# Expert 0's weight scales by TensorE, its last norm in the expert stage, and attention weights loaded ahead of x

## The chip, the core and the metric

One NeuronCore of a Trainium2 runs the whole kernel in one launch. The metric is the device time of one execution in microseconds (us). TensorE multiplies, VectorE and GpSimd do elementwise work and reductions, ScalarE does activations and scaled copies, and SyncE issues the transfers.

## What is computed

A block of a diffusion transformer: a norm with modulation, causal attention, a residual, a second norm with modulation, and then eight dense gated experts whose results are added.

```python
mod = (_silu(L0_c) @ L0_wmod).reshape(L0_c.shape[0], 6, 1, -1)
sa, ca, ga, sb, cb, gb = (mod[:, 0], mod[:, 1], mod[:, 2], mod[:, 3], mod[:, 4], mod[:, 5])
ga = (2 * (ga >= 0) - 1) * jnp.maximum(jnp.abs(ga), 0.25)
gb = (2 * (gb >= 0) - 1) * jnp.maximum(jnp.abs(gb), 0.25)
h = _layernorm(x, axis=-1) * (1 + ca) + sa
x = x + ga * _L0_attn_ref(h, L0_attn_wqkv, L0_attn_wo)
h = _layernorm(x, axis=-1) * (1 + cb) + sb
x = x + gb * _L0_ffn_ref(h, L0_ffn_Wg, L0_ffn_Wu, L0_ffn_Wd)
```

x has 8 batches of 512 tokens and 256 channels; attention has 16 heads of 64; each expert computes (silu(x Wg) * (x Wu)) Wd with 1024 hidden channels, for every token.

## The kernel before

**Numbers.** Every matmul of weight is made of three passes in float16 (`three_passes`, L77 to L82): each operand is split into a high half and a low half, hi·hi, hi·lo and lo·hi are added in PSUM. To split, a tensor is scaled by a power of two that comes from its largest magnitude: a maximum per partition, a maximum over partitions, a few one-column operations, then a scaled copy to float16 (high) and a subtraction (low). Each weight tensor goes through that once.

**The opening** (L244 to L466). SyncE loads the modulation weights, x in eight transfers, the attention weights `wqkv` and `wo`, and two tables. VectorE takes the statistics of all 32 tiles of x (L376, L379) and the maxima of the weights (L394, L397). GpSimd raises the variances to the power -0.5 (L292) and takes the maximum over partitions (L295). The scales follow on VectorE (L402 to L432), then the normalised tiles (`normalised`, L439), TensorE's transposes (L358), ScalarE's modulation and high half (L326, L330) and VectorE's low half (`halves`, L448), batch after batch. ScalarE makes the high halves of `wqkv` and `wo` (L310, L313), GpSimd the low halves of `wqkv` (L299, L301) and VectorE those of `wo` (L459). All engines meet at the block's end.

**The attention stage** (L471 to L1164) is written out head by head, and every engine has a list of its own in program order. At a head's turn TensorE does the next head's scores, this head's transposed scores and the context of the head before; VectorE takes row maxima and finishes the context of two heads before; ScalarE takes exponents and the high half of the probabilities; GpSimd takes the low half (L1113). In the last three heads of the last batch the scales of expert 0's three weights are made as well: `scale_expert` (L895) on VectorE takes four maxima of 512 columns (L151), waits for the maximum over partitions that `reduce_amax` (L191) takes on GpSimd, and does five one-column operations. After the last head come its output product (`last_output`), the residual and the last batch's second norm (`gated`, `residual`, `statistics`, `deviations`, `normalise`, transposes, `modulated_hi`, `modulated_lo`), and expert 0's halves (L1104 on ScalarE, L909 on VectorE). All engines meet again.

**The expert stage** (L1171 to L1443). A tile is one batch of one expert: eight chunks of 128 hidden channels, each with two products up (`up`), an activation on ScalarE (L1296), three VectorE operations (`middle`, L1325 to L1330) and a product down (`down`) two chunks later. The order is a loop over pairs of experts. GpSimd splits the next expert's weights meanwhile, after it has zeroed the sum `acc` (L1439).

## Time and profile before

| | |
|---|---|
| median of 3 runs | 3072.36 us (3071.56 to 3072.47) |
| the profiled execution's own time | 3071.63 us |
| its span, first to last instruction | 3069.8 us |
| busy: TensorE, VectorE, ScalarE, GpSimd | 94%, 61%, 31%, 31% of the span |
| TensorE's mean granted clock | 0.979 of full speed |
| the chain that ended last | 65% matmuls of L80, L81 and L82 |

The span is an average over three stages with different limits: the opening up to 87.5 us, the attention stage up to 1060.6 us, the expert stage for the rest. Rows are read by stage. A time that follows "idle before" is what the engine waited just ahead of that row, with the one that ended the wait. A row with a count merges instructions that follow one another. Of TensorE's clock 1.00 in a window is the higher level, 2.4 GHz; the lower is 1.2 GHz.

### The profile page before, as it was taken

Reading aid. Unit: us, or ns where it says so; the run is one execution under the profiler, and the core shown is the slowest. Engines: PE = TensorE matmul, PEld = TensorE weight load, DVE = VectorE, ACT = ScalarE, POOL = GpSimd, SP = SyncE. Lnnn points to the kernel's source line nnn. Section 1 sums busy time; section 2 is a strip of 40 time slices with the busy share of each in tenths; the row PEclk is TensorE's granted clock in tenths of the full one; section 3 lists DMA queues with packets and bytes.
Section 4 is the critical chain, followed back from the end, with each engine's and each line's share of the span. In section 5 each row is a group of like instructions: output and inputs, shape, how many; then the busy total and the mean of one; then the engine's idle time right before and its main releaser. Section 6 shows DMA issues by size and latency. Waiting matters only on the chain.

```text
span 3069.8 us, 50674 instructions
## 1 busy us (share of the span) xinstructions
PE 2888.3 (94%) x20112; PEld 1593.7 (52%) x20112; DVE 1874.0 (61%) x3396; ACT 955.3 (31%) x1455; POOL 947.2 (31%) x708
## 2 busy tenths in 40 slices
PE   3799999999997499999999999999999999999999
PEld 2467777767766344444444444444444444444444
DVE  7666666666665366556556656556655655665655
ACT  2465566566565211111111111111111111111112
POOL 3377677767775211111102201101111110210120
PEclk8899999999999699999999999999999999999999
DMA  3333343234333110100100100010010010010002
GB/s 137 101 111 92 98 118 110 84 111 118 98 103 113 68 36 0 42 1 0 42 1 0 41 1 0 0 43 1 0 41 1 0 42 1 0 41 1 0 0 96
DMA packets 93183, 145.12 MB, mean 47 GB/s; under 512 B 6352, under 2 KB 54480, under 8 KB 92880
## 3 DMA queue, kind: packets, MB, share of 16 engines
q1 hardware_dynamic: 93008, 142.64, 15.1%
q8 instruction: 128, 2.10, 0.3%
q14 instruction: 47, 0.39, 0.0%
HBM read 100.67 MB, written 41.94 MB: 46 GB/s over the span
## 4 chain that ended last, share of the span: by engine, by line
PE 65%; issue 0%; DVE 0%; DVEq 0%; ACT 0%; ACTq 0%
PE bank L80 22%; PE bank L82 22%; PE bank L81 22%; DVE x_all L1412 0%; PE bank L1288 0%; DVEq L1195 0%; ACT yT L1315 0%; DVE acc L1338 0%; DVEq L1407 0%; DVEq L1412 0%; ACT silu_t L1300 0%; ACTq L1305 0%; DVEq L1409 0%; ACT L1298 0%; ACTq L1315 0%
## 5 line engine op out<-in xcount | busy, mean ns | idle before, releaser
L1296 ACT ACTIVATE silu_t<-bank,g_unscale 128x512 f32<-128x512 f32 x512 | 352.1, 688 | 1635.3 <-PE bank L82 1635.3
L1325 DVE SCALAR_TENSOR_TENSOR mid<-bank,mid_scale,silu_t 128x512 f32<-128x512 f32 x512 | 384.3, 751 | 772.1 <-PE bank L82 772.1
L1113 POOL TENSOR_TENSOR p_lo<-p,p_hi 128x1280 f16<-128x1280 f32 x128 | 340.7, 2661 | 204.7 <-ACT p_hi L1014 189.8
L80 PE MATMUL bank<-hT_hi,w_even 128*128 (+1 forms) x1024 | 388.9, 380 | 7.8 <-ACT silu_t L1300 7.6
L1330 DVE TENSOR_TENSOR mid_lo<-mid,mid_hi 128x512 f16<-128x512 f32 x512 | 384.0, 750 | 17.6
L81 PE MATMUL bank<-hT_lo,w_even 128*128 (+1 forms) x1024 | 388.9, 380 | 0.0
L82 PE MATMUL bank<-hT_hi,w_even 128*128 (+1 forms) x1024 | 388.9, 380 | 0.0
L80 PE MATMUL bank<-hT_hi,w_odd 128*128 (+1 forms) x1024 | 388.1, 379 | 0.0
L81 PE MATMUL bank<-hT_lo,w_odd 128*128 (+1 forms) x1024 | 388.1, 379 | 0.0
L82 PE MATMUL bank<-hT_hi,w_odd 128*128 (+1 forms) x1024 | 388.1, 379 | 0.0
L1328 DVE CAST mid_hi<-mid 128x512 f16<-128x512 f32 x512 | 261.4, 511 | 17.6
L193 POOL TENSOR_TENSOR spare_e<-neg_half 128x2 f32<-128x2 f32 x24 | 4.7, 194 | 830.9 <-DVE w_amax L151 830.9
L816 DVE TENSOR_REDUCE row_max<-bank 128x1 f32<-128x128 f32 (+3 forms) x512 | 227.5, 484 | 36.2 <-PE bank L665 30.6
L1007 ACT ACTIVATE p<-bank,logit_scale 128x384 f32<-128x384 f32 (+1 forms) x384 | 208.7, 615 | 113.8 <-PE bank L687 111.0
L80 PE MATMUL bank<-mid_hi,w_even 128*128 128x512 f16 x512 | 194.0, 379 | 0.0
L81 PE MATMUL bank<-mid_lo,w_even 128*128 128x512 f16 x512 | 194.0, 379 | 0.0
L82 PE MATMUL bank<-mid_hi,w_even 128*128 128x512 f16 x512 | 194.0, 379 | 0.0
L80 PE MATMUL bank<-mid_hi,w_odd 128*128 128x512 f16 x512 | 194.0, 379 | 0.0
L81 PE MATMUL bank<-mid_lo,w_odd 128*128 128x512 f16 x512 | 194.0, 379 | 0.0
L82 PE MATMUL bank<-mid_hi,w_odd 128*128 128x512 f16 x512 | 194.0, 379 | 0.0
L662 PE MATMUL bank<-w_even 128*128 128x128 f16 (+3 forms) x512 | 136.3, 305 | 43.9 <-DVE ctx_lo L859 19.3
L80 PEld LDWEIGHTS bank<-hT_hi,w_even 128*128 128x128 f16 x1024 | 100.4, 98 | 130.0 <-issue 9.9
(190 smaller groups left out, 5050.9 us busy)
## 6 DMA issues: line engine op xcount, KB each, us to landing
rows<-qk_split SPq DMA_DIRECT2D x64, 512.0 KB, 3.4
w_even<-rows SPq DMA_DIRECT2D x128, 256.0 KB, 4.3
w_even<-rows SPq DMA_DIRECT2D x128, 128.0 KB, 2.6
w_f<-wg SPq DMA_DIRECT2D x10, 1024.0 KB, 5.0
w_f<-wu SPq DMA_DIRECT2D x10, 1024.0 KB, 7.2
w_f<-wd SPq DMA_DIRECT2D x10, 1024.0 KB, 9.6
x_all<-x SPq DMA_DIRECT2D x8, 512.0 KB, 9.0
x_t<-x SPq DMA_DIRECT2D x8, 512.0 KB, 5.9
```

Of the source, the lines that this page charges most:

```text
L80: nc.tensor.matmul(out, s[0], m[0], start=first, stop=False)
L81: nc.tensor.matmul(out, s[0], m[1], start=False, stop=False)
L82: return nc.tensor.matmul(out, s[1], m[0], start=False, stop=last)
L193: nc.gpsimd.tensor_tensor(spare, neg_half[:, 0:2], neg_half[:, 0:2], ALU.add)
L662: nc.tensor.matmul(to, q_stack[:, par, i, 0, qt * P:(qt + 1) * P], k_stack[:, par, i, 0:(qt + 1) * P], start=True, stop=False)
L816: nc.vector.tensor_reduce(row_max[:, h % 2, qt:qt + 1], row_scores(qt), AX.X, ALU.max).then_inc(max_done, 1)
L1007: nc.scalar.activation(p32[:, h % 2, to:to + w], bank[bk][:, 0:w], ACT.Exp, scale=logit_scale[:]).then_inc(exp_done, 1)
L1113: nc.gpsimd.tensor_tensor(p_lo[:, h % 2, :], p32[:, h % 2, :], p_hi[:, h % 2, :], ALU.subtract).then_inc(p_lo_done, 1)
L1296: nc.scalar.activation(silu_t[:, j % RING], g_bank[j % 2][:], ACT.Silu, scale=g_unscale[:, p:p + 1]).then_inc(silu_done, 1)
L1325: nc.vector.scalar_tensor_tensor(mid32[:, j % 2], u_bank[j % 2][:], mid_scale[:, p:p + 1], silu_t[:, j % RING], ALU.mult, ALU.mult).then_i ...
L1328: nc.vector.tensor_copy(mid_hi[:, j % RING], mid32[:, j % 2]).then_inc(mhi_done, 1)
L1330: nc.vector.tensor_tensor(mid_lo[:, j % RING], mid32[:, j % 2], mid_hi[:, j % RING], ALU.subtract).then_inc(mlo_done, 1)
```

## The change

The **opening**: `wqkv` is loaded in two halves of 3072 columns, with `wo`, ahead of x. VectorE takes the weights' maxima first, then the statistics of two batches, and those of the other six after the first low half of `wqkv`; GpSimd's power is cut into 8 and 24 columns. Both low halves of `wqkv` move from GpSimd to VectorE (`weights_lo`). Batches 0 and 1 are normalised, transposed and modulated before the gates and the other scales.

The **end of attention**: expert 0's maxima are one reduction for each weight (`expert_tops`), at heads 13 and 14. TensorE transposes the three columns, VectorE reduces and rounds the three values (`expert_bounds`), a small product spreads them over partitions, and VectorE makes all three scales at once (`expert_scales`). GpSimd's `reduce_amax` is gone there. The last output goes to banks 6 and 7 and stays in them.

The **expert stage**: the last batch's residual and second norm are done beside expert 0's first two tiles: `gate_last_rows`, `residual_last` and `statistics_last` on VectorE, the power on GpSimd ahead of the zeroing of `acc`, `normalise_last`, `modulate_last` and `last_hi` on ScalarE, `turn_last` (eight transposes) on TensorE, `last_lo` on VectorE. The first two experts are written out ahead of the loop.

```diff
+                    for k in range(KC):
+                        sp.dma_start(wq(wqkv_f, k), wq(wqkv, k)).then_inc(wq_in[k], 16)
+                    sp.dma_start(wo_f[:].rearrange("p (c n) -> p c n", n=C),
+                                 wo.rearrange("(c p) n -> p c n", p=P)).then_inc(wo_in, 16)
                     for b in range(B):
...
-                                     x.rearrange("(n p) c -> p n c", p=P)[:, b * TT:(b + 1) * TT, :]).then_inc(x_in[b // 4], 16)
-                    sp.dma_start(wqkv_f[:], wqkv).then_inc(p_w_in, 16)
-                    sp.dma_start(wo_f[:].rearrange("p (c n) -> p c n", n=C),
-                                 wo.rearrange("(c p) n -> p c n", p=P)).then_inc(wo_in, 16)
+                                     x.rearrange("(n p) c -> p n c", p=P)[:, b * TT:(b + 1) * TT, :]).then_inc(x_in[b // EARLY > 0], 16)
...
                     pool.wait_ge(var_done, 1)
-                    nc.gpsimd.tensor_tensor(rstd[:], var_eps[:], neg_half[:], ALU.pow).then_inc(rstd_done, 1)
-                    pool.wait_ge(p_amax_done, 6)
+                    nc.gpsimd.tensor_tensor(rstd[:, early], var_eps[:, early], neg_half[:, early], ALU.pow).then_inc(rstd_done, 1)
+                    pool.wait_ge(p_amax_done, 7)
                     nc.gpsimd.partition_all_reduce(amax_all[:], amax[:], P, bass.bass_isa.ReduceOp.max).then_inc(p_amax_reduced, 1)
-                    pool.wait_ge(p_alpha_done, 1)
-                    pool.wait_ge(wq_hi_done, 1)
...
+                    pool.wait_ge(var_done, 2)
+                    nc.gpsimd.tensor_tensor(rstd[:, rest], var_eps[:, rest], neg_half[:, rest], ALU.pow).then_inc(rstd_done, 1)
...
+                    weights_hi(0)
+                    modulated(0)
+                    modulated(1)
+                    weights_hi(1)
+                    output_hi()
+                    gates_out()
+                    for b in range(2, B):
+                        modulated(b)
...
+                    turned(0)
+                    turned(1)
...
+                    def deviations(first, last):
+                        dve.wait_ge(bn_done, first * TT + last * TT)
+                        for t in range(first * TT, last * TT):
+                            nc.vector.bn_aggr(mean_var[:, t, :], stats[:, t, :]).then_inc(bn_done, 1)
+                        dve.wait_ge(bn_done, 2 * last * TT)
+                        tiles = slice(first * TT, last * TT)
+                        nc.vector.tensor_scalar(var_eps[:, tiles], mean_var[:, tiles, 1], EPS, None, ALU.add).then_inc(var_done, 1)
+                    for k in range(KC):
+                        dve.wait_ge(wq_in[k], 16)
+                        nc.vector.tensor_reduce(amax[:, 6 * k:6 * k + 1], wq(wqkv_f, k), AX.X, ALU.max,
...
+                    def weights_lo(k):
+                        dve.wait_ge(wq_hi_done, k + 1)
+                        nc.vector.scalar_tensor_tensor(wq(wqkv_lo, k), wq(wqkv_f, k), alpha[:, 2:3], wq(wqkv_hi, k),
+                                                       ALU.mult, ALU.subtract)
...
+                    weights_lo(0)
+                    statistics(range(EARLY, B))
+                    deviations(EARLY, B)
+                    halves(0, 0)
+                    halves(1, 1)
+                    weights_lo(1)
                     dve.wait_ge(wo_hi_done, 1)
                     nc.vector.scalar_tensor_tensor(flat(wo_lo[:]), wo_f[:], alpha[:, 3:4], flat(wo_hi[:]),
                                                    ALU.mult, ALU.subtract)
...
+                    dve.wait_ge(rstd_done, 2)
+                    normalised(2, 0)
+                    normalised(3, 1)
+                    for b in range(4, B):
+                        halves(b - 2, b % 2)
+                        normalised(b, b % 2)
+                    for b in (B - 2, B - 1):
+                        halves(b, b % 2)
...
+                            if last and h == H - 1:
+                                pe.wait_ge(amax_done, 3)
+                                pe.wait_ge(pair_free, turn(B, 0))
+                                nc.tensor.transpose(bank[6][0:3, 0:P], w_top[:], ident32[:]).then_inc(top_full, 1)
                             if not first or h >= 1:
                                 context(*earlier(b, h, 1))
+                            if last and h == H - 1:
+                                pe.wait_ge(top_done, 1)
+                                nc.tensor.matmul(bank[7][:, 0:3], top_one[0:3, :].to_broadcast([3, P]), top_diag[:],
+                                                 start=True, stop=True).then_inc(amax_reduced, 3)
...
+                    def expert_tops(which):
+                        for i in which:
+                            last = nc.vector.tensor_reduce(w_top[:, i:i + 1], w_f[:, i, :], AX.X, ALU.max, apply_absolute_value=True)
+                        return last
...
+                    def expert_bounds():
+                        dve.wait_ge(top_full, 1)
+                        nc.vector.tensor_reduce(top[:], bank[6][0:3, 0:P], AX.X, ALU.max).then_inc(bound_done, 2)
+                        dve.wait_ge(bound_done, 2)
+                        nc.vector.tensor_scalar(top[:], top[:], TINY, None, ALU.max).then_inc(bound_done, 2)
+                        dve.wait_ge(bound_done, 4)
+                        nc.vector.tensor_scalar(top[:].bitcast(I32), top[:].bitcast(I32), EXPONENT, None, ALU.bitwise_and).then_inc(bound_done, 2)
+                        dve.wait_ge(bound_done, 6)
+                        nc.vector.tensor_scalar(top_diag[:], ident32[0:3, 0:3], top[:], None, ALU.mult).then_inc(top_done, 1)
...
+                    def expert_scales():
+                        dve.wait_ge(amax_reduced, 3)
+                        nc.vector.tensor_copy(w_pow2[:, 0, :], bank[7][:, 0:3]).then_inc(pow_done, 3)
+                        dve.wait_ge(pow_done, 3)
+                        nc.vector.reciprocal(w_ipow2[:, 0, :], w_pow2[:, 0, :]).then_inc(ipow_done, 3)
+                        dve.wait_ge(ipow_done, 3)
+                        nc.vector.tensor_tensor(w_alpha[:], w_ipow2[:, 0, :], w_step[:], ALU.mult).then_inc(alpha_done, 3)
...
-                                scale_expert(h - (H - 3))
+                                expert_tops((0, 1))
+                            if last and h == H - 2:
+                                expert_tops((2,)).then_inc(amax_done, 3)
                             if last and h == H - 1:
-                                derive_first(dve, 0, 3)
-                                derive_second(dve, 0, 0)
+                                expert_bounds()
...
                     heads(B - 1, range(H), False, True)
+                    finish_context(B - 1, H - 2)
+                    expert_scales()
                     context_lo(B - 1, H - 3)
-                    finish_context(B - 1, H - 2)
                     finish_context(B - 1, H - 1)
+                    derive_first(dve, 0, 3)
+                    derive_second(dve, 0, 0)
+                    weights_lo(0)
                     context_lo(B - 1, H - 1)
-                    for half in range(2):
-                        gated(B - 1, half, turn(B, half), [z[:, 0:C] for z in last_banks[2 * half:2 * half + 2]])
-                        residual(B - 1, half, turn(B, half))
-                    statistics(B - 1)
-                    weights_lo(0)
                     weights_lo(1)
                     weights_lo(2)
-                    modulated_lo(B - 1)
...
                     context_hi(B - 1, H - 3)
-                    context_hi(B - 1, H - 1)
...
-                    for i in range(3):
-                        if i == 1:
-                            normalise(B - 1)
-                        act.wait_ge(alpha_done, i + 1)
-                        nc.scalar.activation(w_even[:, 0, i, :], w_f[:, i, :], ACT.Copy, scale=w_alpha[:, i:i + 1]).then_inc(w_hi_done, 1)
-                    modulated_hi(B - 1, turn(B, 2), rope_no(B - 1, G - 1, K) + 1)
-                    shifted_hi(B - 1, turn(B, 2))
+                    weights_hi(0)
+                    weights_hi(1)
+                    context_hi(B - 1, H - 1)
+                    weights_hi(2)
...
-                            if last and h >= H - 3:
-                                reduce_amax(pool, h - (H - 3), spare32[:])
...
+                    sp.wait_ge(x1_done, 2)
+                    sp.dma_start(x1_v[:, LAST * TT:, :], x1_t[:]).then_inc(x1_stored, 16)
+                    sp.wait_ge(x1_stored, 16)
                     sp.dma_start(x1_all[:], x1_v).then_inc(x1_in, 16)
...
+                    def turn_last():
+                        pe.wait_ge(x1_xhat, 1)
+                        pe.wait_ge(x1_gated, 1)
+                        for k in range(KC):
+                            for tt in range(TT):
+                                last = nc.tensor.transpose(y_bank[1][k][:, tt * P:(tt + 1) * P], xhat[:, tt, k * P:(k + 1) * P], ident32[:])
+                        last.then_inc(x1_turned, 1)
+                    def expert(p, e, first=False):
+                        if first:
+                            for j in range(LAG, FC):
+                                up(0, 0, 0, j)
+                                down(0, 0, 0, 0, j - LAG)
+                                if j == 5:
+                                    turn_last()
+                            cross(0, 0, 0, 0, 0, 0, 1)
+                            pe.wait_ge(x1_read, 1)
+                            tile(0, 0, 1, 1)
+                            cross(0, 0, 1, 1, 0, 0, 2)
...
+                        nc.scalar.activation(flat(hT_hi[:, LAST]), flat(h32), ACT.Copy).then_inc(x1_hi, 1)
+                    act.wait_ge(scal_done, 1)
+                    for j in range(FC):
+                        gates(0, chunk_no(0, 0, j), j)
+                        if j == 2:
+                            normalise_last()
+                        if j == 6:
+                            modulate_last()
+                        if j == 7:
...
+                    gate_last_rows()
+                    residual_last(0)
+                    middle(0, chunk_no(0, 0, 0), 0)
+                    residual_last(1)
+                    statistics_last()
+                    middle(0, chunk_no(0, 0, 1), 1)
+                    expert(0, 0, True)
...
+                    pool.wait_ge(x1_agg, 1)
+                    nc.gpsimd.tensor_tensor(var_eps[:, 0:TT], mean_var[:, 0:TT, 1], eps_rows[:], ALU.add).then_inc(x1_var, 1)
...
+                    nc.gpsimd.tensor_tensor(shift[:], shift[:], rstd[:, 0:TT], ALU.mult).then_inc(x1_shift, 1)
                     nc.gpsimd.memset(acc[:], 0.0).then_inc(acc_zero, 1)
                     with pool.Fori(0, E // 2) as ep:
...
```

**What moved, GpSimd, opening.** The rows from the power to the block's end, before, where ISA without operands stands for an instruction around the reduction over partitions:

```order
L292 TENSOR_TENSOR rstd<-var_eps,neg_half 128x32 [waits var_done,const_pool]
L295 ISA
L295 ISA amax_all<-amax 128x6 [waits amax_done]
L299 ISA
L299 TENSOR_SCALAR wqkv_f<-wqkv_f,alpha 128x6144 [waits wq_hi_done,alpha_done]
L301 TENSOR_TENSOR w_f<-wqkv_f,w_f 128x6144 [waits wq_scaled]
```

and of the change:

```order
L310 TENSOR_TENSOR rstd<-var_eps,neg_half 128x8 [waits var_done,const_pool]
L313 ISA
L313 ISA amax_all<-amax 128x7 [waits amax_done]
L316 ISA
L316 TENSOR_TENSOR rstd<-var_eps,neg_half 128x24 [waits var_done]
```

The two large operations on `wqkv_f` and `w_f` (its halves) are gone, and the power stands on both sides of the reduction.

**What moved, VectorE, opening.** The rows of the change behind the gates' last row, where before `wo_lo` (L459) and the loop of normalised tiles stood; `w_f` holds the halves of `wqkv`:

```order
L478 SCALAR_TENSOR_TENSOR w_f<-wqkv_f,alpha,w_f 128x3072 [waits wq_hi_done]
L406 BN_STATS stats<-x_all 128x6 [waits x_in_rest]
L406 BN_STATS stats<-x_all 128x6 x23
L411 BN_AGGR mean_var<-stats 128x2 [waits bn_done]
L411 BN_AGGR mean_var<-stats 128x2 x23
L414 TENSOR_SCALAR var_eps<-mean_var 128x24 [waits bn_done]
L474 TENSOR_TENSOR hT_lo<-h,hT_hi 128x1024 [waits hhi_done] x2
L478 SCALAR_TENSOR_TENSOR w_f<-wqkv_f,alpha,w_f 128x3072 [waits wq_hi_done]
L512 SCALAR_TENSOR_TENSOR wo_lo<-wo_f,alpha,wo_hi 128x2048 [waits wo_hi_done]
L465 TENSOR_SCALAR xhat_two<-x_all,mean_var,rstd 128x256 [waits tr_full,rstd_done]
```

The statistics of 24 tiles and two low halves stand ahead of the third batch's normalised tiles (L465).

**What moved, VectorE, end of attention.** Before, from head 13's last operations on:

```order
L893 TENSOR_TENSOR hT_lo<-rot_part,hT_hi 128x1024 [waits hhi_done2]
L151 TENSOR_REDUCE w_amax<-w_f 128x1 x4
L159 TENSOR_REDUCE w_bound<-w_amax_all 128x1 [waits e_amax_reduced]
L163 TENSOR_SCALAR w_bound<-w_bound 128x1 [waits e_bound_done]
L167 TENSOR_SCALAR w_pow<-w_bound 128x1 [waits e_bound_done]
L172 RECIPROCAL w_ipow<-w_pow 128x1 [waits e_pow_done]
L176 TENSOR_SCALAR w_alpha<-w_ipow,w_step 128x1 [waits e_ipow_done]
L859 TENSOR_TENSOR ctx_lo<-bank,ctx_hi 128x512 [waits ctx_part]
L816 TENSOR_REDUCE row_max<-bank 128x1 [waits s_full] x4
L848 RECIPROCAL inv_sum<-bank 128x4 [waits pv_full]
```

and of the change, from the same place:

```order
L946 TENSOR_TENSOR hT_lo<-rot_part,hT_hi 128x1024 [waits hhi_done2]
L951 TENSOR_REDUCE w_top<-w_f 128x1 [waits e_w_in]
L951 TENSOR_REDUCE w_top<-w_f 128x1
L913 TENSOR_TENSOR ctx_lo<-bank,ctx_hi 128x512 [waits ctx_part]
L870 TENSOR_REDUCE row_max<-bank 128x1 [waits s_full] x4
L902 RECIPROCAL inv_sum<-bank 128x4 [waits pv_full]
L906 TENSOR_TENSOR ctx_rows<-bank,inv_sum 128x4x64 [waits inv_done,ct_full]
L951 TENSOR_REDUCE w_top<-w_f 128x1
L902 RECIPROCAL inv_sum<-bank 128x4 [waits pv_full]
L906 TENSOR_TENSOR ctx_rows<-bank,inv_sum 128x4x64 [waits inv_done]
```

No row waits for GpSimd's maximum (`e_amax_reduced`) between the heads any more.

## Rows read from the trace of the kernel before

**Rows 1.** Stage windows: stretch, length, busy us (count) by engine, PEclk, DMA share, GB/s.

```profile
984.00:1062.50 78.50, 27.34 (x295) 23.04 (x296) 30.93 (x69) 19.50 (x25) 15.52 (x14) 0.65 0.03 8
...
1062.50:3069.80 2007.30, 1999.63 (x9280) 909.07 (x9280) 1193.75 (x1929) 362.32 (x528) 284.81 (x337) 1.00 0.05 19
```

**Rows 2.** Waits, 984 to 1062 us: waiter, awaited, total us, times, longest.

```profile
DVE w_bound L159 <- POOL w_amax_all L194: 28.4, 3, 12.1
...
PE bank L749 <- ACT xhat L1020: 10.3, 1, 10.3
```

**Rows 3.** The timeline, VectorE, attention's end: start us, us, what, count.

```profile
984.96 2.46 DVE L151 TENSOR_REDUCE w_amax<-w_f 128x1 f32<-128x512 f32 x4
...
994.82 0.68 DVE L859 TENSOR_TENSOR ctx_lo<-bank,ctx_hi 128x512 f16<-128x512 f32 x1
...
997.73 0.42 DVE L852 TENSOR_TENSOR ctx_rows<-bank,inv_sum 128x256 f32<-128x256 f32 x1
...
1046.88 2.32 DVE L909 SCALAR_TENSOR_TENSOR w_even<-w_f,w_alpha,w_even 128x2048 f16<-128x2048 f32 x1
...
1059.34 1.22 DVE L893 TENSOR_TENSOR hT_lo<-rot_part,hT_hi 128x1024 f16<-128x1024 f32 x1
```

**Rows 4.** The timeline, GpSimd, the same stretch.

```profile
993.50 0.39 POOL L194 PARTITION_ALL_REDUCE w_amax_all<-w_amax  x1 [5.82 <-issue]
...
1001.21 2.60 POOL L1113 TENSOR_TENSOR p_lo<-p,p_hi 128x1280 f16<-128x1280 f32 x1 [7.32 <-issue]
...
1060.84 6.92 POOL L1439 MEMSET acc<- 128x8192 f32 x1 [10.06 <-POOLq L570]
```

**Rows 5.** The timeline, ScalarE, the same stretch.

```profile
1003.47 1.27 ACT L1014 ACTIVATE p_hi<-p 128x1280 f16<-128x1280 f32 x1
```

**Rows 6.** The timeline, TensorE, the same stretch.

```profile
999.90 1.04 PE L682 MATMUL bank<-w_even 128*128 128x128 f16 x8
...
1030.86 0.41 PE L80 MATMUL bank<-wo_hi,ctx_hi 128*128 128x256 f16 x1
...
1036.10 0.60 PE L727 MATMUL bank<-ident,ctx_rows 128*128 128x128 f32 x4
...
1042.32 0.27 PE L82 MATMUL bank<-wo_hi,ctx_lo 128*128 128x256 f16 x1
```

**Rows 7.** The chain that ended last, expert stage's beginning: start us, us.

```profile
1063.07 0.43 PE bank L81
...
1066.48 0.22 PE bank L80
```

**Rows 8.** The timeline, VectorE, opening.

```profile
19.91 5.32 DVE L376 BATCH_NORM_STATS2 stats<-x_all 128x6 f32<-128x256 f32 x16 [0.67 <-DMA x_all<-x]
...
34.95 2.28 DVE L397 TENSOR_REDUCE amax<-wo_f 128x1 f32<-128x2048 f32 x1
...
39.38 0.46 DVE L402 TENSOR_SCALAR bound<-amax_all 128x1 f32<-128x1 f32 x2 [2.15 <-POOL amax_all L295]
...
45.65 7.69 DVE L443 TENSOR_SCALAR xhat_two<-x_all,mean_var,rstd 128x256 f32<-128x256 f32 x8 [0.17 <-DVE xhat_two L436]
...
53.25 13.97 DVE L459 SCALAR_TENSOR_TENSOR wo_lo<-wo_f,alpha,wo_hi 128x2048 f16<-128x2048 f32 x1
...
67.15 1.37 DVE L443 TENSOR_SCALAR xhat_two<-x_all,mean_var,rstd 128x256 f32 x4
...
86.27 1.23 DVE L452 TENSOR_TENSOR hT_lo<-h,hT_hi 128x1024 f16<-128x1024 f32 x1 [1.30 <-ACT hT_hi L330]
```

**Rows 9.** The timeline, GpSimd, opening.

```profile
27.86 5.48 POOL L292 TENSOR_TENSOR rstd<-var_eps,neg_half 128x32 f32<-128x32 f32 x1 [22.45 <-DVE var_eps L381]
...
38.95 0.40 POOL L295 PARTITION_ALL_REDUCE amax_all<-amax  x1 [5.61 <-issue]
...
53.26 11.81 POOL L301 TENSOR_TENSOR w_f<-wqkv_f,w_f 128x6144 f16<-128x6144 f32 x1
```

**Rows 10.** The timeline, TensorE, opening.

```profile
81.34 1.97 PE L358 MATMUL bank<-ident,xhat_two 128*128 128x128 f32 x8 [0.56 <-DVE xhat_two L443]
```

More of the change, by code:

```diff
@@ L788, in last_output @@
                     def last_output(half, chunks):
-                        for tt in (2 * half, 2 * half + 1):
-                            for c in chunks:
+                        for c in chunks:
+                            for tt in (2 * half, 2 * half + 1):
                                 rows = slice(tt * P, (tt + 1) * P)
                                 c_part = (ctx_hi[:, (B - 1) % 2, c, rows], ctx_lo[:, (B - 1) % 2, c, rows])
-                                last = three_passes(nc, last_banks[tt][:, 0:C], c_part,
-                                                    (wo_hi[:, c, :], wo_lo[:, c, :]), c == 0, c == CC - 1)
-                        return last
-                    pe.wait_ge(pair_free, turn(B, 0))
+                                three_passes(nc, pair[half][:, (tt % 2) * C:(tt % 2 + 1) * C], c_part,
+                                             (wo_hi[:, c, :], wo_lo[:, c, :]), c == 0 and tt % 2 == 0, c == CC - 1 and tt % 2 == 1)
                     context_columns(B - 1, H - 3, TT * H * B)
@@ L1270, in _ @@
                         up(0, 0, 0, j)
-                    with pe.Fori(0, E // 2 - 1) as ep:
+                    expert(0, 0, True)
+                    to_next_expert(0, 0)
+                    expert(1, 1)
+                    to_next_expert(1, 1)
+                    with pe.Fori(1, E // 2 - 1) as ep:
                         for p in range(2):
@@ L1350, in cross, with gate_last_rows, residual_last, statistics_last @@
                         collect(p, e, t, a)
-                    def expert(p, e):
-                        with dve.Fori(0, B // 2 - 1) as tp:
+                    def gate_last_rows():
+                        for tt in range(TT):
+                            last = nc.vector.tensor_tensor(xhat[:, tt, :], y_bank[1][tt // 2][:, (tt % 2) * C:(tt % 2 + 1) * C], gate_last[:], ALU.mult)
+                        last.then_inc(x1_gated, 1)
+                    def residual_last(half):
+                        tiles = slice(2 * half, 2 * half + 2)
+                        dve.wait_ge(x1_gated, 1)
+                        nc.vector.tensor_tensor(flat(x1_t[:, tiles, :]), flat(xhat[:, tiles, :]), flat(x1_t[:, tiles, :]),
+                                                ALU.add).then_inc(x1_done, 1)
+                        dve.wait_ge(x1_done, half + 1)
+                        for tt in (2 * half, 2 * half + 1):
+                            last = nc.vector.bn_stats(x1_stats[:, tt, :], x1_t[:, tt, :])
+                        last.then_inc(x1_bn, 1)
+                    def statistics_last():
+                        dve.wait_ge(x1_bn, 2)
+                        for tt in range(TT):
+                            last = nc.vector.bn_aggr(mean_var[:, tt, :], x1_stats[:, tt, :])
+                        last.then_inc(x1_agg, 1)
+                    def last_lo():
+                        dve.wait_ge(x1_hi, 1)
+                        nc.vector.tensor_tensor(flat(hT_lo[:, LAST]), flat(h32), flat(hT_hi[:, LAST]), ALU.subtract).then_inc(x1_lo, 1)
+                    def expert(p, e, first=False):
+                        def pair_of_tiles(tp, opening=False):
                             n = 3 * e + 3 + tp
@@ L1370, in odd @@
                                     invert_pow2(dve, 1 - p, tp, n)
+                                if opening and j == 4:
+                                    last_lo()
                                 if j == 6:
@@ L1378, in expert @@
                             cross(p, e, 2 * tp + 1, 1, p, e, 2 * tp + 2)
+                        if first:
+                            pair_of_tiles(0, True)
+                        with dve.Fori(1 if first else 0, B // 2 - 1) as tp:
+                            pair_of_tiles(tp)
                         def derive(j):
```

259 lines of the change are left out of this document (141 added, 118 removed).

## The prediction, made before the run

> **What bounds the kernel now.** I read the windows by stage first. From 1062.5 us to the end TensorE is busy 1999.6 of 2007.3 us at the full clock [rows 1]: nothing can be saved there without taking matmuls away, and the change takes none away. From 984 to 1062.5 us it is busy 27.3 of 78.5 us at 0.65 of the clock [rows 1]. The waits of that stretch say why: three times VectorE waits for GpSimd's maximum over partitions, 28.4 us in all, and later TensorE waits 10.3 us for the last batch's norm [rows 2]. The reduction itself shows 0.39 us; ahead of each stand 5.8 us, and behind it 7.3 us until the next `p_lo`, that the profile calls issue [rows 4]. So one trip to GpSimd and back costs it some 13 us, and `p_lo`, which TensorE needs for the next context, stands behind it. In the opening VectorE is the one to follow: 7.69 us for eight operations of which four take 1.37 elsewhere, and 13.97 us for one `wo_lo` [rows 8].
>
> **The end of attention.** The trip through GpSimd is replaced by reductions, a transpose and a small product. I follow the new order in the old times from 984.96 us, where the first maxima began [rows 3].
> - Two maxima of 2048 columns at 2.28 us each [rows 8]: 989.5. From `ctx_lo` to the end of `ctx_rows` took 994.82 to 998.15, 3.33 us with TensorE's scores inside [rows 3]: 992.9. The third maximum: 995.1, no wait in it.
> - TensorE started head 15's transposed scores 1.75 us after that `ctx_rows` end (999.90 against 998.15) [rows 3, 6]: now 994.6. The high half of its probabilities ended 4.84 us later, at 1004.74 [rows 5, 6]: now 999.5; `p_lo`, no longer behind a reduction, takes 2.60 us [rows 4]: 1002.1. The exchange of the maxima (a transpose behind the scores, four small VectorE operations, a small product behind the context, three more operations) I estimate to end near 1000.7, so it lies beside this.
> - The last context takes about 1.7 us as its like did: 1003.8. The output product ran from 1030.86 to 1042.59 [rows 6], 11.7 us, with the last transposes inside: 1015.5.
> - VectorE: those transposes ended 5.84 us after the product began [rows 6], now at 1009.6; a copy by ScalarE (0.6, estimate), `ctx_lo` 0.68 [rows 3], and two low halves of 2.32 us [rows 3] end at 1015.6. Both ends agree.
>
> The stage ended at 1060.56 [rows 3] and now at 1015.6: **44.9 us saved**. Here the residual, the norm, the transposes and the modulation are out of the way as well; they go beside expert 0. There TensorE pays eight transposes, 1.97 us at the lower level [rows 10], about **1.0 us** at the higher. Their input goes through VectorE (residual, statistics), GpSimd and ScalarE in some 13 us from the stage's first matmul; the transposes stand behind the sixth chunk, some 20 us in, so TensorE should not wait. VectorE's second `middle` comes about 1.3 us later, which the two chunks between `up` and `down` cover.
>
> The expert stage's first matmuls stood 0.43 us apart and later 0.22 [rows 7]: nine slow ones cost 1.9 us behind a pause of 20 us. The pause will be about 2 us behind 11.7 us of dense work, so I take the **1.9 us** as saved, with nothing as the other end.
>
> **The opening.** Loads first: 5632 KB (modulation weights, x) had landed at 19.91 [rows 8]. The same number of bytes is now modulation weights, `wqkv` and `wo`, so two batches of x land by 23.5 at the latest; I take 22.
> - Statistics of 8 tiles 2.67 us, and a quarter of the 2.63 us between the last statistics (25.23) and the power (27.86) [rows 8, 9]: 25.3. The power of 32 columns took 5.48 us [rows 9], so 8 take 1.4: 26.7. From the power's end at 33.34 to VectorE's first row behind the reduction at 39.38 are 6.04 us [rows 8, 9], though the maxima were done 2.15 us ahead: 32.8, against 39.38. So this part gains 6.6 us.
> - Then VectorE's list is longer than before. The scales to the first tile take 39.38 to 45.65, 6.27 us, one more operation 0.25, two batches of tiles 2.74 [rows 8]: 42.1. A low half of `wqkv`, 3072 columns at 2.32 us for 2048 [rows 3], 3.5: 45.5. Statistics of 24 tiles 8.0 and what follows them 2.0: 55.5. One `halves` 1.23 [rows 8], 56.7; another 1.23, a low half 3.5, `wo_lo` 2.3, the third batch's tiles 1.4.
> - GpSimd's power of 24 columns, 4.1 us by the same measure, starts in that place. What it does to VectorE no row shows: at one end nothing, at the other it holds VectorE's `halves` for all 4.1 us. The nearest rows are `wo_lo`, started 53.25 and ended 67.22, 2.1 us after GpSimd's 11.81 us subtraction had ended (65.07) [rows 8, 9]: same kind of operands, same kind of GpSimd instruction. So I take 4.1. The third batch's tiles end at 69.2.
> - From there a pair of batches turns in 1.23 + 1.37 + 1.97 + 2.96 us (`halves`, tiles, transposes, and 83.31 to 86.27 for ScalarE) [rows 8, 10], 7.5, since `halves` of one pair now stands ahead of the next pair's tiles. 69.2 + 1.97 + 2.96 + 2 x 7.5 + 2.5 for the last batch + 1.23 = 92.9, against 87.50 [rows 8]: **5.4 us lost**, or 1.3 without the hold.
>
> The Trainium skill, page "SBUF — State Buffer", section "Who interferes with whom", says of the port pair that VectorE and GpSimd share: "Whoever issues first gets the shared pair for the whole instruction; the other fully blocks", and counts a VectorE operation with two SBUF inputs against a GpSimd one that reads SBUF. By that rule the hold is certain and the sum is the one with 5.4; the rows on `wo_lo` agree with it.
>
> **Sum.** Profiled execution 3071.63 us, 0.7 under the median of 3072.36. 3071.63 - 44.9 + 1.0 - 1.9 + 5.4 = 3031.2: **3031 us**.
>
> **The rivals.**
> - *The power holds nothing*, since a power of few columns may touch memory seldom. The opening loses 1.3: 3027 us. For it: no row shows a power holding anything. Against: `wo_lo`.
> - *The zeroing of `acc` holds VectorE.* It takes 6.92 us on GpSimd [rows 4] and moves behind the last norm, from ahead of the first `middle` to beside the third. If the cast in `middle` waits it out, the chunk's halves are some 7 us late, the two chunks between cover all but 1.3: 3032.5. Against: in the trace it never stood beside a cast. The same section of the Trainium skill counts a cast in a 2-port mode against any GpSimd operation, reads or not; by that the cast waits, and no run here shows it yet.
> - *The output product runs at the lower level.* TensorE is thinly used ahead of it. Then most of its 96 steps cost 0.2 instead of 0.11 us, 9 more: 3040. Against: before, it rose after six steps (0.41 at its beginning, 0.27 at its end) [rows 6], out of a longer pause.
> - *A new wait for the norm* takes the place of the 10.3 us [rows 2]: TensorE finds the last norm not ready at `turn_last`, because ScalarE or GpSimd take it late. At most the old wait comes back: 3041. Against: some 7 us of room.
> - *Slower than before.* The waits and transposes inside expert 0 keep TensorE at the lower level there. A tile of 31 us at the full clock then costs 31 more; from 1.3 tiles on the gain of 40 is gone, with two it is 3093. Against: once risen, the stage shows 1.00 throughout [rows 1].
>
> **How the numbers follow.** Forecast 0.52; power free 0.26; zeroing 0.08; slow output 0.05; norm late 0.06; slower 0.03. About 0.2%, 6 us, is what a measurement can tell from no change. Below 3027 lie a transposition at the higher level in the opening (3 x 1.0 us) and a clock that stays up through heads 14 and 15 (some 2.6 us): 3021. Above stand loads 1.5 us late, the first matmuls slow after all (1.9), and the two cases near 3040. Range 3021 to 3041. Faster 0.96, same 0.01, slower 0.03.
>
> **What would show it.** Right: no reduction over partitions between heads 13 and 15; `p_lo` right behind the high half; the expert stage beginning 38 to 41 us earlier than 1062.5; the opening ending near 93, with one `halves` some 4 us long beside the power of 24 columns; no wait of TensorE ahead of `turn_last`. Wrong: an opening that ends before 87, a TensorE wait over 3 us in the first two tiles, or an attention stage that ends after 1026.

## The result and the profile after

The changed kernel took 3025.12 us in its profiled execution; its ratio to the kernel before is 0.9848, interval 0.9825 to 0.9872. Two of its four executions were in a slower state (3114.94 and 7208.35 us) and are left out of that ratio, as in every comparison here. Run again beside the first experiments it took 3025.29 us against 3071.89, ratio 0.9846 (0.9832 to 0.9859): 46.6 us faster. Forecast was 3031, range 3021 to 3041.

The windows of the end of attention and of the expert stage, columns as in [rows 1]:

```profile
984.00:1015.00 31.00, 23.73 (x270) 19.81 (x266) 23.50 (x38) 13.76 (x16) 7.94 (x3) 0.89 0.00 1
1015.00:3023.30 2008.30, 1998.63 (x9288) 909.45 (x9288) 1204.55 (x1945) 367.96 (x537) 288.12 (x341) 1.00 0.05 19
```

The last stage is what it was, the one ahead of it shrank from 78.5 to 31 us and runs at 0.89 instead of 0.65 of the clock. VectorE's timeline from the first maxima to the last low half, where [rows 3] had 75.6 us:

```profile
984.17 4.47 DVE L951 TENSOR_REDUCE w_top<-w_f 128x1 f32<-128x2048 f32 x2
988.56 0.68 DVE L913 TENSOR_TENSOR ctx_lo<-bank,ctx_hi 128x512 f16<-128x512 f32 x1
...
991.53 2.28 DVE L951 TENSOR_REDUCE w_top<-w_f 128x1 f32<-128x2048 f32 x1
...
996.34 0.28 DVE L957 TENSOR_REDUCE top<-bank 3x1 f32<-3x128 f32 x1 [1.98 <-PE bank L824]
...
998.51 2.35 DVE L972 TENSOR_TENSOR w_alpha<-w_ipow,w_step 128x3 f32<-128x3 f32 x1
1000.78 0.68 DVE L913 TENSOR_TENSOR ctx_lo<-bank,ctx_hi 128x512 f16<-128x512 f32 x1
...
1009.92 4.60 DVE L976 SCALAR_TENSOR_TENSOR w_even<-w_f,w_alpha,w_even 128x2048 f16<-128x2048 f32 x2
```

The three scales stand at 1000.86, and the low halves end at 1014.52: 30.35 us from the first row. GpSimd's timeline beside it, and TensorE's waits of 984 to 1017 us (total us, times, longest):

```profile
989.06 2.61 POOL L1177 TENSOR_TENSOR p_lo<-p,p_hi 128x1280 f16<-128x1280 f32 x1 [2.34 <-ACT p_hi L1079]
998.24 2.60 POOL L1177 TENSOR_TENSOR p_lo<-p,p_hi 128x1280 f16<-128x1280 f32 x1 [6.57 <-ACT p_hi L1079]
```

```profile
PE bank L765 <- POOL p_lo L1177: 3.9, 2, 2.5
PE bank L710 <- DVE ctx_lo L913: 2.3, 1, 2.3
PE bank L80 <- ACT silu_t L1393: 1.9, 1, 1.9
PE bank L829 <- DVE top_diag L963: 0.4, 1, 0.4
```

Each `p_lo` follows its high half; no issue time stands ahead of it as in [rows 4]. TensorE waits 8.5 us in all. The opening, VectorE and below it GpSimd, to be held against [rows 8, 9]:

```profile
21.68 2.70 DVE L406 BATCH_NORM_STATS2 stats<-x_all 128x6 f32<-128x256 f32 x8
...
33.36 0.21 DVE L439 TENSOR_SCALAR amax_all<-amax_all 128x1 f32<-128x1 f32 x1 [8.10 <-POOL amax_all L313]
...
42.52 3.41 DVE L478 SCALAR_TENSOR_TENSOR w_f<-wqkv_f,alpha,w_f 128x3072 f16<-128x3072 f32 x1
45.85 7.93 DVE L406 BATCH_NORM_STATS2 stats<-x_all 128x6 f32<-128x256 f32 x24
...
55.63 2.39 DVE L474 TENSOR_TENSOR hT_lo<-h,hT_hi 128x1024 f16<-128x1024 f32 x2
57.95 3.40 DVE L478 SCALAR_TENSOR_TENSOR w_f<-wqkv_f,alpha,w_f 128x3072 f16<-128x3072 f32 x1
61.28 2.34 DVE L512 SCALAR_TENSOR_TENSOR wo_lo<-wo_f,alpha,wo_hi 128x2048 f16<-128x2048 f32 x1
63.54 2.66 DVE L465 TENSOR_SCALAR xhat_two<-x_all,mean_var,rstd 128x256 f32<-128x256 f32 x8
69.61 1.23 DVE L474 TENSOR_TENSOR hT_lo<-h,hT_hi 128x1024 f16<-128x1024 f32 x1 [3.41 <-ACT hT_hi L347]
...
86.47 1.23 DVE L474 TENSOR_TENSOR hT_lo<-h,hT_hi 128x1024 f16<-128x1024 f32 x1 [1.20 <-ACT hT_hi L347]
```

```profile
55.81 5.11 POOL L316 TENSOR_TENSOR rstd<-var_eps,neg_half 128x24 f32<-128x24 f32 x1 [22.49 <-DVE var_eps L414]
```

The power of 24 columns runs from 55.81 to 60.92 beside two `halves` and a low half of `wqkv`, and all three take what they take alone. `wo_lo`, with nothing beside it, takes 2.34 instead of 13.97 us. The opening ends at 87.70 (87.50 before), and VectorE stands 8.10 us in the middle of it.

In the expert stage the first matmul starts at 1016.46, against 1062.49, and takes 0.38 us where it took 0.59: the higher clock. The row of that matmul, VectorE's cast of the third chunk, the zeroing beside it (its line, with the shortest, median and longest in ns), TensorE's wait and the eight transposes, from four views of the changed kernel:

```profile
1016.46 0.38 PE L80 MATMUL bank<-hT_hi,w_even 128*128 128x512 f16 x1 [1.91 <-ACT silu_t L1393]
```

```profile
1025.50 6.50 DVE L1458 CAST mid_hi<-mid 128x512 f16<-128x512 f32 x1
```

```profile
L1620 POOL MEMSET acc<- x1: 6921/6921/6921, 1024.8 to 1024.8; 128x8192 f32 x1
```

```profile
1032.79 0.39 PE L80 MATMUL bank<-mid_hi,w_even 128*128 128x512 f16 x1 [0.63 <-DVE mid_lo L1460]
1037.98 1.04 PE L1329 MATMUL bank<-ident,xhat 128*128 128x128 f32 x8
```

The cast, 0.43 us elsewhere, ends with the zeroing; TensorE loses 0.63 us by it.

### The profile page after: what moved, and what is told of

It reads as the page before. It is cut to its first block, busy times and chain, and to the rows that moved or that the text cites. A ratio compares the mean times of both kernels' runs of the same rounds, so it can differ in the third digit from the quotient of the medians.

```text
span 3023.3 us, 50389 instructions
## 1 busy us (share of the span) xinstructions
PE 2884.9 (95%) x20115; PEld 1592.8 (53%) x20115; DVE 1866.1 (62%) x3384; ACT 955.9 (32%) x1457; POOL 927.7 (31%) x702
## 4 chain that ended last, share of the span: by engine, by line
PE 65%; DVE 1%; issue 0%; ACT 0%; DVEq 0%; ACTq 0%
PE bank L80 22%; PE bank L82 22%; PE bank L81 22%; DVE mid_hi L1458 0%; DVE x_all L1585 0%; DVE mid L1455 0%; PE bank L1381 0%; DVE mid_lo L1460 0%; ACT L1391 0%; DVEq L1260 0%; PE bank L1329 0%; ACT yT L1445 0%; DVE x_stats L1496 0%; DVE x_t L1492 0%; DVE acc L1468 0%
## 5 line engine op out<-in xcount | busy, mean ns | idle before, releaser
L1458 DVE CAST mid_hi<-mid 128x512 f16<-128x512 f32 x512 | 267.6, 523 | 17.6
```

The costliest lines, as they stand in the source:

```text
L1458: nc.vector.tensor_copy(mid_hi[:, j % RING], mid32[:, j % 2]).then_inc(mhi_done, 1)
```

## The experiments

My theory after the result: all of the gain is at the end of attention, most of it from GpSimd's trips, because a trip delays `p_lo`; the opening is worth nothing, as the power holds nothing there.

The changed kernel's time is 3025.29 us, from the group of runs of experiments 1 and 2; it was not timed again in the later groups. The kernel before took 3071.89 us there, 3073.44 beside experiments 4, 5 and 7, and 3072.70 beside 3 and 6. So a difference from the changed kernel across groups is uncertain by 1 to 2 us.

**1. The opening alone, and everything else alone.** In one kernel the opening of before was put back into the changed kernel (with `gate_last`, which the expert stage reads); in the other the kernel before got the new opening. The core of the first edit:

```diff
-                    weights_lo(0)
-                    statistics(range(EARLY, B))
-                    deviations(EARLY, B)
...
+                    nc.gpsimd.tensor_tensor(wqkv_lo.rearrange("p k g n -> p (k g n)"), wqkv_f[:],
+                                            wqkv_hi.rearrange("p k g n -> p (k g n)"), ALU.subtract)
...
+                    nc.scalar.activation(gate_last[:], bank[B // 2][:, C:], ACT.Copy)
```

> The changed kernel once more, unchanged, beside the three runs that undo a part of it. Every theory expects 3025 us (3024 to 3027) against 3072 for the kernel before, with the opening's last low half ending near 87.7 us and VectorE's last low half of the expert's weights near 1014.5 us.

> The changed kernel with the opening of the kernel before put back (loads, GpSimd's subtraction for the low half of wqkv, one power of 32 columns, one group of statistics). Theory: the whole gain comes from the end of attention, the new opening is worth nothing (it ended 87.70 against 87.50 us): 3025 us, within 1 us of the changed kernel, and one low half of some 14 us is back in the opening. Rival: the new opening costs something that the end of its VectorE list does not show, or gives back something in the heads (which stood 1.0 us earlier at 984 us than the opening's end explains): then this run differs by 1 to 5 us from the changed kernel.

> The kernel before with the new opening alone (its end of attention as before). Theory: the opening moves the time by no more than 1 us either way, 3071 to 3073 us. Rival, the step of the prediction that a power of 24 columns holds VectorE: 3076 to 3078 us with one low half of hT some 4 us long. If the heads' 1.0 us belongs to the new opening, 984.96 us turns into 984.2 here.

Measured: 3025.29 for the changed kernel, 3023.04 with the old opening, 3069.28 against 3071.89 for the new opening alone (ratio 0.9989, 0.998 to 0.9998). By the first pair the new opening costs 2.2 us, by the second it gains 2.6, both more than the 1 us that I had expected. The 4 to 6 us that a hold would cost in the second (3076 to 3078) are excluded. The profiles put the first projection at 88.02 and 87.88 in the changed kernel, 87.96 with the old opening, 87.82 in the kernel before: less than 0.3 us apart. So what remains lies behind the opening, and part of it in the heads. In 70 of 72 places (the batches 2 to 7 of the twelve profiled executions) the distance between ScalarE's `p_hi` of heads 14 and 15 is either 8.5 or 10.1 to 10.2 us. The same place in two executions of the same kernel, the changed one, in TensorE's timeline, first where it is short, then where it is long:

```profile
433.35 0.34 PE L710 MATMUL bank<-w_even 128*128 128x384 f16 x1 [1.91 <-DVE ctx_lo L913]
...
434.60 0.38 PE L82 MATMUL bank<-hT_hi,w_f 128*128 128x512 f16 x1
```

```profile
432.93 0.34 PE L710 MATMUL bank<-w_even 128*128 128x384 f16 x1 [1.91 <-DVE ctx_lo L913]
...
434.19 0.63 PE L82 MATMUL bank<-hT_hi,w_f 128*128 128x512 f16 x1
```

Behind the same wait of 1.91 us the clock stays at 2.4 GHz in one (1.00 over 433.0 to 438.5 us) and falls to 1.2 GHz in the other (0.69). By that distance it fell in 5 of the 6 batches in the kernel before, in 4 in both executions of the changed one, and in 3 with the old opening, which also lacked 2.2 us in one more of these places, where the wait of 1.91 us itself is missing. At 1.7 us each that is the size of the differences, so an opening's worth of 2 us can't be read from these medians. What opening_alone's own median owes to it stays open: its profiled span was 3069.9 against 3069.8 us. There the first maxima began at 982.52 us, 2.4 ahead of the kernel before and with 4 falls, but the expert stage's first matmul only 0.6 ahead (1061.91).

**2. Only the norm moved.** The scales of expert 0 go back to GpSimd; the last norm stays in the expert stage.

```diff
-                                expert_tops((0, 1))
...
+                            if last and h >= H - 3:
+                                scale_expert(h - (H - 3))
...
+                                reduce_amax(pool, h - (H - 3), spare32[:])
```

> The changed kernel with expert 0's maxima over partitions back on GpSimd in heads 13 to 15; the last norm stays inside the expert stage. Theory: GpSimd's three trips cost about 27 us of the 45 and the norm about 18: the output product is back near 1030 us, but the expert stage begins right behind it, near 1043 us, and the time is 3052 us (3048 to 3056). Rival: the trips alone set the end, and the norm was hidden beside them: 3070. Other rival: the norm was most of it: 3035 or less.

Measured: 3050.81 us (ratio 0.9929, 0.9916 to 0.9943). The trips cost 25.5 us with the norm out of the way, and the norm's move alone (with the new opening) gains 21.1. TensorE's waits there:

```profile
PE bank L766 <- DVE ctx_rows L899: 26.0, 4, 13.8
PE bank L711 <- DVE ctx_lo L906: 7.8, 1, 7.8
```

**3. Only the scales moved.** The last norm goes back to the end of attention, and the expert stage is the old one.

```diff
+                        last_output(half, (CC - 1,)).then_inc(pair_full, 1)
+                    transposes(B - 1, turn(B, 2))
...
+                        gated(B - 1, half, turn(B, half), (pair[half][:, 0:C], pair[half][:, C:]))
+                        residual(B - 1, half, turn(B, half))
+                    statistics(B - 1)
```

> The changed kernel with the last norm back at the end of attention (residual, norm, transposes, modulation, store of x1) and the expert stage of the kernel before; the scales stay on TensorE. Theory: the two halves of the change at this end add up. The norm in the expert stage with GpSimd's trips left in gained 3071.9 - 3050.8 = 21.1 us, both together 46.6, so the scales alone gain 25.5: 3046 us; worked out from the trace instead, the norm's chain of 18.0 us (1042.6 to 1060.6 in the kernel before) and the slow first matmuls (1.9) come back and the eight transposes (1.0) go: 3044 us. Rival: the norm's chain could hide beside the scales' own work once GpSimd is out of it, so that moving the norm was worth little: below 3035 us.

Measured: 3044.14 us (0.991, 0.9893 to 0.9926), at the value worked out from the trace; but its four runs lie between 3042.32 and 3046.70, so they don't tell that value from the sum of the parts, 3046. Alone the two gain 21.1 and 28.6, 49.7 together; the 3 more than both at once are inside this spread too. The rival, a norm that hides beside the scales (below 3035), is excluded. The wait that the norm leaves is back:

```profile
PE bank L799 <- ACT xhat L1094: 12.3, 1, 12.3
```

**4. Trips that nobody waits for.** Three reductions of constants on GpSimd, behind `p_lo` of heads 13 to 15 (extra work, no result used).

```diff
                             probabilities_lo(b, h)
+                            if last and h >= H - 3:
+                                nc.gpsimd.tensor_tensor(spare32[:, H - 1 - h, 4:6], neg_half[:, 0:2], neg_half[:, 0:2], ALU.add)
+                                nc.gpsimd.partition_all_reduce(spare32[:, H - 1 - h, 0:4], neg_half[:, 0:4], P, bass.bass_isa.ReduceOp.max)
```

> The changed kernel with three reductions over partitions put back on GpSimd, one behind each low half of the probabilities of heads 13 to 15, on constants; nothing waits for their results and VectorE's scales stay on TensorE. Theory A: a trip costs by delaying GpSimd's next p_lo, whoever waits for the maximum. In the changed kernel p_lo of head 13 ends at 986.7 and that of head 15 at 1000.8 us; with 13.7 us of trip behind the first and the second it ends at 1019.3, so the time is 3043 us (3040 to 3047), and what is left to 3050.8 us (scales by GpSimd, norm in the expert stage) is VectorE's own waits. Theory B: the cost was VectorE standing still for the maximum, so trips without a waiter cost nothing: 3025 us.

Measured: 3042.79 us (0.9898, 0.9883 to 0.9914), 17.5 over the changed kernel, or 16.0 if each is held against the kernel before of its own group: theory A. GpSimd's timeline and TensorE's wait:

```profile
987.07 0.19 POOL L1217 TENSOR_TENSOR spare<-neg_half 128x2 f32<-128x2 f32 x1
993.18 0.39 POOL L1218 PARTITION_ALL_REDUCE spare<-neg_half  x1 [5.93 <-issue]
1000.76 2.59 POOL L1178 TENSOR_TENSOR p_lo<-p,p_hi 128x1280 f16<-128x1280 f32 x1 [7.20 <-issue]
...
1017.11 2.59 POOL L1178 TENSOR_TENSOR p_lo<-p,p_hi 128x1280 f16<-128x1280 f32 x1 [7.47 <-issue]
```

```profile
PE bank L766 <- POOL p_lo L1178: 19.9, 2, 13.0
```

No engine waits for the maximum, and TensorE still loses 19.9 us to `p_lo`; the third trip stands behind the last `p_lo`. So of the 25.5 us some 16 to 17.5 are GpSimd being away. The other 8.0 to 9.5 are put down to VectorE standing still for the answers by difference only; TensorE's waits agree, 35.7 us in all in norm_only and 27.2 here.

**5. A subtraction where the power stands.** 2560 columns of x, result unused, ahead of the power of 24 columns.

```diff
                     pool.wait_ge(var_done, 2)
+                    nc.gpsimd.tensor_tensor(stacks[:, 0:10 * C], flat(x_all[:, 0:10, :]), flat(x_all[:, 10:20, :]), ALU.subtract)
                     nc.gpsimd.tensor_tensor(rstd[:, rest], var_eps[:, rest], neg_half[:, rest], ALU.pow).then_inc(rstd_done, 1)
```

> The changed kernel with a GpSimd subtraction of 2560 columns of x (result unused, some 4.9 us) put ahead of the power of 24 columns, so that both stand beside VectorE's same list of low halves. Theory: what holds VectorE is the kind of GpSimd instruction, not that GpSimd works: beside the subtraction one low half takes 4 to 6 us instead of 1.2 or 3.4; beside the power, again 5.1 us, all take what they take alone. Time some 4 us over the changed kernel, 3029 us. Rival: nothing is held at all in this place (the long wo_lo of the kernel before had another cause): every low half keeps its length, and only the third batch's tiles come 2.5 us late, 3027.5 us.

GpSimd's timeline, then VectorE's:

```profile
55.88 6.47 POOL L316 TENSOR_TENSOR w_even<-x_all 128x2560 f16<-128x2560 f32 x1 [22.48 <-DVE var_eps L415]
62.32 5.19 POOL L317 TENSOR_TENSOR rstd<-var_eps,neg_half 128x24 f32<-128x24 f32 x1
```

```profile
55.70 7.73 DVE L475 TENSOR_TENSOR hT_lo<-h,hT_hi 128x1024 f16<-128x1024 f32 x2
63.35 3.40 DVE L479 SCALAR_TENSOR_TENSOR w_f<-wqkv_f,alpha,w_f 128x3072 f16<-128x3072 f32 x1
```

The pair of `halves` takes 7.73 instead of 2.39 us: the second ends 1.1 us, its own length, behind the subtraction. The power behind it again leaves a low half at 3.40. The time, 3032.26 us in one run (3029 expected), is 7 above the changed kernel. Of that 5.4 stand at the opening's end already (the last `halves` but one at 89.45 against 84.05), as much as the pair is longer (5.3); the rest comes behind. So a busy GpSimd alone doesn't hold VectorE; a subtraction does and this power doesn't. The two differ in the operation and in their columns, 2560 and 24, and no run tells which of these decides.

**6. The zeroing in pieces.**

```diff
-                    nc.gpsimd.memset(acc[:], 0.0).then_inc(acc_zero, 1)
+                    for t in range(B):
+                        for k in range(KC):
+                            last = nc.gpsimd.memset(acc[:, k, t, :], 0.0)
+                    last.then_inc(acc_zero, 1)
```

> The changed kernel with the zeroing of acc as 16 pieces of 512 columns instead of one of 8192. Theory: a cast waits for the GpSimd instruction that was issued before it and for no more, so the cast of the third chunk takes under 1.3 us instead of 6.5, and TensorE's wait of 0.6 us for a low half in the first tile is gone; the time changes by less than a run shows, 3024 to 3026 us. Rival: the cast is held until the last piece, as GpSimd keeps what it holds from piece to piece: again some 6.5 us.

Measured: 3025.00 us in one run; the cast of the third chunk beside the pieces, and the pieces:

```profile
1025.65 0.56 DVE L1458 CAST mid_hi<-mid 128x512 f16<-128x512 f32 x1
```

```profile
L1622 POOL MEMSET acc<- x16: 519/521/797, 1024.9 to 1032.5; 128x512 f32 x16
```

The cast waits for one piece at most, and TensorE's 0.63 us are gone from the list of waits; the time can't show so little.

**7. The statistics in VectorE's pause, then the tiles sooner.** First the statistics of six batches move ahead of the wait for the reduction, with a semaphore for each pair of batches:

```diff
                     deviations(0, EARLY)
+                    statistics(range(EARLY, B))
+                    deviations(EARLY, B)
...
                     weights_lo(0)
-                    statistics(range(EARLY, B))
-                    deviations(EARLY, B)
```

> The changed kernel with the statistics of the last six batches of x moved from behind the first low half of wqkv into VectorE's 8.1 us of waiting for GpSimd's reduction. Theory: the opening is one list of VectorE's, and what leaves it ahead of its end comes off the time: 7.93 + 1.69 + 0.18 us; x has landed by some 30 us, so the reduction's first reader is not late. The opening ends near 78 us, the time is 3015.5 us (3013 to 3019). Rival: the list is bound elsewhere (ScalarE's copies, or the power of 24 columns behind the reduction, which ends too late for the third batch's tiles): 3020 to 3025 us.

Measured: 3017.05 us (0.9817, 0.9803 to 0.983), 8.2 under the changed kernel; the opening ends at 79.39, 8.3 sooner. The reduction's first reader came 1.5 us later (34.87 against 33.36), as 9.8 us of work don't fit into a pause of 8.1; that is what is missing of 9.8. Then, with this and the pieces of experiment 6:

```diff
                     halves(1, 1)
+                    dve.wait_ge(rstd_done, 2)
+                    normalised(2, 0)
+                    normalised(3, 1)
                     weights_lo(1)
```

> As the run with the early statistics, and with the tiles of the third and fourth batch ahead of the second low half of wqkv and of wo's low half, so that VectorE works on these while TensorE and ScalarE turn the third batch (3.4 us of waiting there now); the zeroing of acc in 16 pieces. Theory: another 3 us, the opening ends near 75 us and the time is 3012 us (3009 to 3016); no cast in the first tile is held for 6.5 us, none takes more than 1.3 us. Rival: the tiles wait for the power of 24 columns, and the gain over the early statistics is nothing.

Measured: **3012.98 us**, ratio 0.9804 (0.9791 to 0.9818): 12.3 us under the changed kernel and the best version here. VectorE's timeline and TensorE's first projection:

```profile
25.16 7.96 DVE L406 BATCH_NORM_STATS2 stats<-x_all 128x6 f32<-128x256 f32 x24
33.16 1.69 DVE L411 BATCH_NORM_AGGREGATE mean_var<-stats 128x2 f32<-128x6 f32 x24
...
49.73 2.67 DVE L467 TENSOR_SCALAR xhat_two<-x_all,mean_var,rstd 128x256 f32<-128x256 f32 x8
...
57.90 1.22 DVE L476 TENSOR_TENSOR hT_lo<-h,hT_hi 128x1024 f16<-128x1024 f32 x1
```

```profile
76.31 0.59 PE L80 MATMUL bank<-hT_hi,w_f 128*128 128x512 f16 x1 [4.22 <-PEq L259]
```

The statistics fill the pause, the low halves fill the 3.4 us ahead of the third batch's `halves`, and the heads begin 11.7 us sooner.

## Why the prediction was right in sign and off by 6 us

Its sum, term by term, against the two profiled executions (3071.63 and 3025.12 us):

| term | predicted | measured | from |
|---|---|---|---|
| end of attention | -44.9 | -45.25 | 75.60 to 30.35 |
| opening | +5.4 | +0.2 | 87.50 to 87.70 |
| first expert matmuls and transposes | -1.9 + 1.0 | -0.47 | 2007.31 to 2006.84 |
| heads in between | 0 | -0.99 | 984.96 to 984.17, less the opening's 0.2 |
| sum | 3031.2 | 3025.12 | |

- **The step that failed** is the +5.4 of the opening: it took the power of 24 columns as holding VectorE for all 4.1 us. I priced that by `wo_lo` beside a subtraction [rows 8, 9], the nearest row, but of another operation. Rival one, that the power holds nothing, was the case: its 3027 is nearer than the forecast. Experiment 5 shows the power and a subtraction in the same place. Two of the prediction's signs failed with this step: no `halves` took 4 us, and the expert stage began 46.0 us earlier, not 38 to 41. The measured time lies inside the range because the range reached below rival one's 3027, not because the forecast's sum held. The rule of the Trainium skill, page "SBUF — State Buffer", section "Who interferes with whom", that two SBUF inputs on VectorE contend with a GpSimd instruction that reads SBUF, agrees with the subtractions and with `w_alpha`, which took 2.35 us for three columns until `p_lo` ended at 1000.84; for the power the measurement decides against it: the second `halves`, issued behind it, took 1.2 us.
- **The rest of the opening** came out as worked: the first low half of `wqkv` at 42.5 (predicted 42.1), the statistics' end at 55.6 (55.5). Of the 5.2 us missed (92.9 against 87.70) 4.5 are there at the third batch's `halves`, 69.61 against 74.1 as worked out, the hold's 4.1 and 0.4 of small terms; most of the rest are two pairs of batches at 7.22 us, not 7.5.
- **The end of attention** held, step by step: third maximum 993.8 on its own start of 984.17, 9.6 us in (predicted 10.1); scales 16.7 us in (predicted 15.7, the 2 us of `w_alpha` beside `p_lo` not foreseen and off the path); last `p_lo` 16.7 us in (17.1); end 30.35 (30.64). That the trip, not the wait for its answer, is most of the price was argued from [rows 4] and is shown by experiment 4.
- **The zeroing** held a cast, as the second rival said, for 6.50 us; the two chunks between covered all but 0.63, not all but 1.3. The same section of the Trainium skill counts a cast in a 2-port mode against any GpSimd operation; this trace agrees, 6.50 us beside a memset that reads nothing.
- **The expert stage**: the transposes took 1.04 us at the higher clock, as priced, the first matmuls were fast, and no wait stood ahead of `turn_last`. With 0.63 lost to the cast the sum is -0.3 against -0.47 measured.
- **The heads** were taken as unchanged. The 0.99 us are inside what the clock's falls at head 14 move from one execution to the next, at 1.7 us each; that they come from these is not shown.
- **The other rivals**: 15 of the 96 steps of the output product took 0.40 to 0.42 us, the others mostly 0.27; at 0.21 instead of 0.11 us from step to step that is 1.5 us of the 9 that a slow product would have cost. The late norm and a stage at the lower clock did not happen: the expert stage shows 1.00.

## What to carry to other kernels

A reduction over partitions between two elementwise operations cost GpSimd's queue some 13 us here (5.7 to 6.0 ahead of 0.39, 6.7 to 7.6 behind), whoever read the answer; look at what stands behind it there before looking at who waits for it. Price a contention (two engines holding each other up) by a row with the same operation on both sides, and give it less weight when only the engine is the same. Where an engine waits in the middle of a list that it is itself the bound of, move later work of its own into the pause: here 8.1 us of pause gave 8.2 us.

## What the runs showed of the hardware that was not expected

- The GpSimd power of 24 columns does not hold VectorE's two-input operations, but it can be late by one: it took 5.11 and 5.19 us where a `halves` had been issued just ahead, 4.21 and 4.41 in the two runs where none had. That it touches memory only briefly would fit both; no run shows it.
- VectorE and GpSimd hold each other in both directions: the subtraction of 2560 columns took 6.47 us behind a `halves` of 1.2, close to twice the 2.6 of 1280 columns and that. An addition of 4 columns on GpSimd took 2.21 us in the kernel before, started at 1047.06 beside VectorE's low half of 1046.88 [rows 3], and 0.20 in the changed kernel, at 1023.06, beside a `middle` operation that reads one input from `bank`.
- Behind the same wait of 1.91 us TensorE's clock falls in some batches of one execution and not in others, at 1.7 us each.
